# Value copies and patch-cell sorting on ScalarE instead of GpSimd, and a shorter chain for the softmax shifts, in a vision tower on one core

**Profile.** The page is one execution under the profiler, slowest core; times in us unless marked ns, Lnnn a source line. Parts: engine busy times, 40 slices in busy tenths (PEclk is TensorE's granted clock), DMA queues, the critical chain, the costliest instruction groups (busy, mean ns, idle before and its releaser), DMA issues.

```text
span 8247.4 us, 136637 instructions
## 1 busy us (share of the span) xinstructions
PE 7184.2 (87%) x45893; PEld 4177.5 (51%) x45893; DVE 5918.4 (72%) x10839; ACT 4073.6 (49%) x5175; POOL 1224.3 (15%) x989
## 2 busy tenths in 40 slices
PE   4688888899888889988888988888998888899887
PEld 3345555455555445555454555544555554455554
DVE  3667777776777776777777677777767777776776
ACT  1244455554445555445555544555544555554454
POOL 1101111111111110111111011111111111101111
PEclk8789899999999999999999999999999999999998
DMA  2111122122112212211212211221221122122112
GB/s 55 31 35 38 34 44 49 32 49 49 32 38 46 45 35 49 45 35 39 46 35 46 49 38 34 44 49 32 49 49 33 37 46 49 32 49 49 31 39 45
DMA packets 378835, 342.33 MB, mean 42 GB/s; under 512 B 124834, under 2 KB 368486, under 8 KB 377956
## 3 DMA queue, kind: packets, MB, share of 16 engines
q1 hardware_dynamic: 377956, 331.13, 18.3%
HBM read 215.26 MB, written 135.91 MB: 43 GB/s over the span
## 4 chain that ended last, share of the span: by engine, by line
PE 57%; DVE 24%; issue 9%; ACT 6%; POOL 1%; DVEq 1%; PEldq 0%; DMA 0%; ACTq 0%; SPq 0%; POOLq 0%
PE PS L2138 12%; PE PS L1820 7%; PE PS L1847 7%; PE PS L2043 7%; PE PS L1824 4%; PE PS L1810 4%; DVE decays L1386 3%; ACT big L1295 3%; DVE smax L1738 3%; PE PS L1952 2%; PE PS L2141 2%; PE PS L1865 2%; PE PS L1983 2%; DVE gated L1394 2%; DVE gated L1393 2%
## 5 line engine op out<-in xcount | busy, mean ns | idle before, releaser
L1738 DVE TENSOR_REDUCE smax<-PS 128x1 f32<-128x732 f32 (+1 forms) x2338 | 2114.8, 915 | 1202.1 <-PE PS L2141 778.0
L1295 ACT ACTIVATE big<-PS 128x732 f32<-128x732 f32 (+1 forms) x2304 | 1783.0, 777 | 2392.6 <-PE PS L2141 1562.9
L2138 PE MATMUL PS<-big 96*128 96x366 bf16 (+3 forms) x9284 | 2246.8, 337 | 384.9 <-DVE smax L1738 102.7
L2138 PEld LDWEIGHTS PS<-big 96*128 96x128 bf16 (+3 forms) x9284 | 817.3, 105 | 1690.7 <-issue 565.1
L2141 PE MATMUL PS<-negbig,identb 128*128 128x128 bf16 (+4 forms) x5416 | 1169.5, 217 | 0.0
L2043 PE MATMUL PS<-big,V 128*17 128x366 f32 (+1 forms) x9248 | 985.3, 502 | 45.9 <-issue 25.9
L999 POOL TENSOR_SCALAR V<-Vn 128x384 f32<-128x384 f32 x98 | 152.2, 1553 | 4104.7 <-ACT Vn L1187 3682.5
L2141 PEld LDWEIGHTS PS<-negbig,identb 128*128 128x128 bf16 (+1 forms) x5416 | 568.3, 105 | 169.3 <-issue 45.8
L1820 PE MATMUL PS<-xTE,w_in 128*128 128x366 f32 x816 | 353.9, 562 | 102.3 <-DVE smax L1738 87.2
L1295 ACT ACT_TABLE_LOAD x224 | 287.4, 1283 | 131.9 <-issue 109.6
L1952 PE MATMUL PS<-w_out,gated 128*128 128x192 f32 x1224 | 241.0, 363 | 94.0 <-PEq L1942 60.5
(11 more groups left out here) (286 smaller groups left out, 11437.5 us busy)
## 6 DMA issues: line engine op xcount, KB each, us to landing
big<-scr_qk SPq DMA_DIRECT2D x1188, 91.5 KB, 3.9
scr_qk<-decays SPq DMA_DIRECT2D x132, 411.8 KB, 3.3
scr_tok<-hX SPq DMA_DIRECT2D x34, 567.0 KB
scr_emb<-scr_tok SPq DMA_DIRECT2D x35, 546.8 KB
scr_h<-hY SPq DMA_DIRECT2D x33, 576.0 KB, 3.0
hX<-scr_h SPq DMA_DIRECT2D x32, 576.0 KB, 8.3
hX<-scr_base SPq DMA_DIRECT2D x32, 567.0 KB
inner<-scr_emb SPq DMA_DIRECT2D x34, 480.0 KB
```

What stands on the lines that cost most here:

```text
L1295: a.activation(halves(PT[0:w, GH * (n % 2) + hh, :]), pv.wide(job, w), ACT.Exp).then_inc(pv.free(job), 1)
L1738: v.tensor_reduce(smax[0:w, hd, j:j + 1], pv.wide(job, w), AX.XY, ALU.max).then_inc(pv.free(job), 1)
L2138: ins = t.matmul(pv.slot(job)[0:w, c, 0:CW], lhsT=left[0:n_rows, 128 * j:128 * j + w], rhs=right[0:n_rows, c0:c0 + CW], start=True, stop=l ...
```

**Timings so far.**

| | us |
|---|---|
| median of 3 runs | 8249.43 (8246.75 to 8253.58) |
| the profiled execution | 8249.99 |
| span of its trace | 8247.4 |
| PE busy (TensorE matmul) | 7184.2 (87%) |
| PEld busy (TensorE weight load) | 4177.5 (51%) |
| DVE busy (VectorE) | 5918.4 (72%) |
| ACT busy (ScalarE) | 4073.6 (49%) |
| POOL busy (GpSimd) | 1224.3 (15%) |

**Computes.**

```python
h = tokens(x)                                   # (32, 731, 192)
h = h + mamba(layernorm(h))                     # y1 in the kernel
h = h + experts(layernorm(h))                   # y2
h = h + attention(layernorm(h))                 # y2 (q, k, v), the middle, z
h = h + tree(layernorm(h))                      # z

# attention
q, k, v = split(x @ w_qkv)
attn = q @ k.T * SCALE
attn = attn * (1.0 - temperature * eye)
attn = softmax(attn)
out = (attn @ v).reshape(b, n, c) @ w_proj + b_proj
```

**Modification.** The copies of values (`copy_values`) and the sorting of cells become ScalarE activations with the function Copy, at places of their own in the tables of beats: the sorting at beat 64, the copy of heads 0 to 3 at beat 62, of heads 4 to 7 at beat 70, of heads 8 to 11 at beat 5. The GpSimd stream loses them; the memset that puts the row of ones back comes after its last `du`. The shifts of four heads take six VectorE operations instead of nine: the negation writes bfloat16 at once, the rest is formed in one operation, both parts are copied to `shift` in one, and are then added to `smid` one after the other. Only the rounding of that last sum differs.

```diff
--- before.py
+++ after.py
@@ -89,7 +89,7 @@
 Z_TENSOR = [(0, "pv", []), (4, "oT2", ["oT2"]), (7, "aoT", ["aoT0", "aoT1"]), (15, "att0", ["att0"]),
             (15, "att1", ["att1"]), (27, "x4T", ["x4T0", "x4T1"]), (29, "tree", ["tree"]), (33, "coefT", ["coefT"]),
             (37, "out0", ["out0"]), (37, "out1", ["out1"])]
-Z_SCALAR = [(7, "aoT"), (27, "x4T"), (31, "gelu"), (33, "coefT")]
+Z_SCALAR = [(5, "vc2"), (7, "aoT"), (27, "x4T"), (31, "gelu"), (33, "coefT")]
 Z_VECTOR = [(3, "take"), (4, "heads_a"), (4, "heads_b"), (15, "att0"), (15, "att1"), (15, "ln4"), (29, "tree"),
             (32, "coef"), (37, "out")]
 Y2_TENSOR = [(3, "x2T", ["x2T0", "x2T1"]), (4, "route", ["route"]), (9, "hotT", ["hotT"]), (13, "hid0", ["hid0"]),
@@ -102,7 +102,7 @@
              (24, "restk0"), (29, "lastq0"), (31, "lastk0"), (32, "prod1"), (33, "restq1"), (34, "restk1"),
              (39, "lastq1"), (41, "lastk1"), (51, "self")]
 VAL_TENSOR = [(31, "v0", ["v0"]), (61, "v1", ["v1"])]
-VAL_SCALAR = [(31, "v0"), (61, "v1")]
+VAL_SCALAR = [(31, "v0"), (61, "v1"), (62, "vc0"), (70, "vc1")]
 Y1_TENSOR = [(21, "xnT", ["xnT0", "xnT1"]), (25, "xz0", ["xz0"]), (32, "xz1", ["xz1"]), (39, "xz2", ["xz2"]),
              (52, "proj", ["proj"]), (55, "dt0", ["dt0"]), (56, "dt1", ["dt1"]), (57, "dt2", ["dt2"]),
              (58, "Cc", ["Cc"]), (58, "Bc", ["Bc"]), (64, "B15", ["B15"]), (66, "C15", ["C15"]),
@@ -121,7 +121,7 @@
 RES_VECTOR = [(20, "hn")]
 FRONT_TENSOR = [(66, "fb1", ["fb1"]), (66, "fb2", ["fb2"]), (69, "ft0", ["ft0"]), (69, "ft1", ["ft1"]),
                 (72, "ft2", ["ft2"])]
-FRONT_SCALAR = [(66, "fb1"), (66, "fb2")]
+FRONT_SCALAR = [(64, "sort"), (66, "fb1"), (66, "fb2")]
 FRONT_VECTOR = [(69, "ft0"), (69, "ft1"), (72, "ft2")]
 
 
@@ -178,7 +178,7 @@
 LEADIN = Places(merged_jobs(LEADIN_BEAT, Y2_TENSOR, VAL_TENSOR, Y1_TENSOR, GATE_TENSOR), FIRST.turns)
 BODY = Places(merged_jobs(0, Z_TENSOR, Y2_TENSOR, VAL_TENSOR, Y1_TENSOR, GATE_TENSOR, FRONT_TENSOR), [FIRST.turns[k] + LEADIN.turns[k] for k in range(SLOTS)])
 ENDING = Places(all_jobs(Z_TENSOR), [BODY.before[k] + B * BODY.turns[k] for k in range(SLOTS)])
-LEADIN_LINKS = 8
+LEADIN_LINKS = 5
 
 TAIL_STEPS = 1 + 8 * ND
 COUNTS = dict(
@@ -188,7 +188,7 @@
     tail_exp=ND * NG, tail_used=NG, tail_links=NG * TAIL_STEPS, gated_ready=1, y_moments=2, y_rstd=2, x2_ready=6,
     logits_ready=1, exp_ready=1, hot_ready=1, x3_ready=6, selfprod_ready=2, rest_ready=4, parts2_ready=4, split_ready=4,
     y1_links=33, y2_links=7, y1_pool_links=6, y2_pool_links=1, q_parts_out=32, k_parts_out=32, stack_in=192, h_out=16,
-    shift_ready=3, shift_out=48, shift_in=48, self_exp=3, last_exp=1, pv_done=18, pv_taken=3, v_copied=3, ao_ready=3, m_links=30,
+    shift_ready=3, shift_out=48, shift_in=48, self_exp=3, last_exp=1, pv_done=18, pv_taken=3, v_copied=3, ao_ready=3, m_links=21,
     hx_in=16, x4_moments=1, x4_rstd=1, x4_ready=6, tree_ready=1, tree_gelu=1, coef_ready=1, out_stored=32, z_links=17,
     z_pool_links=1, cells_in=192, cells_sorted=1, base_in=16, tok_out=16, tok_moved=16, row_of_ones=1,
 )
@@ -993,18 +993,6 @@
                 g.tensor_tensor(rsY[:, 0, :], rsY[:, 1, :], minus_half, ALU.pow).then_inc(y_rstd, 1)
                 return last
 
-            def copy_values(group):
-
-                heads = slice(GH * group, GH * group + GH)
-                g.tensor_scalar(V[:, :, heads, 0:DH], Vn[:, :, DH * GH * group:DH * GH * (group + 1)]
-                                .rearrange("p j (h d) -> p j h d", d=DH), 1.0, 0.0, ALU.mult, ALU.add).then_inc(v_copied, 1)
-
-            def next_values(places, i):
-
-                for q in range(2):
-                    g.wait_ge(free[places.slot[f"v{q}"]], places.freed(i, f"v{q}"))
-                    g.sem_inc(waits_apart, 1)
-
             def y1_rest(n, pv, link, i=None):
 
                 def du(m):
@@ -1019,21 +1007,19 @@
                 g.wait_ge(delta_ready, at(n, "delta_ready", 3))
                 g.tensor_tensor(du15[:, :, :], dl[:, :, 0:LS], u[:, :, 0:LS], ALU.mult).then_inc(du15_ready, 1)
                 du(1)
-                if i is not None:
-                    sort_cells(i, pv)
                 g.wait_ge(end_ready, at(n, "end_ready", 1))
                 g.sem_inc(waits_apart, 1)
                 g.partition_all_reduce(alive[:, 1:2], alive[:, 0:1], 128, bass.bass_isa.ReduceOp.max).then_inc(alive_ready, 1)
                 du(2)
+                if i is not None:
+                    g.wait_ge(du_ready, at(n, "du_ready", 3))
+                    g.sem_inc(waits_apart, 1)
+                    ones_row(i)
                 for m in range(ND):
                     g.wait_ge(pv.free(f"xz{ND + m}"), pv.freed(f"xz{ND + m}"))
                     g.sem_inc(waits_apart, 1)
                     g.wait_ge(main_ready, at(n, "main_ready", m + 1))
                     g.tensor_tensor(gated[:, m, 0:T2], gated[:, m, 0:T2], zs[:, m, :], ALU.mult).then_inc(gate_ready, 1)
-                    if m == 0 and i is not None:
-                        g.wait_ge(ao_ready, at(i, "ao_ready", 3))
-                        g.sem_inc(waits_apart, 1)
-                        copy_values(1)
                 assert rstd(n, 1, link) == COUNTS["y1_pool_links"]
 
             def z_rstd(n):
@@ -1044,18 +1030,8 @@
                 g.wait_ge(z_pool_links, at(n, "z_pool_links", 1))
                 g.tensor_tensor(rsX[:, 0, :], rsX[:, 1, :], minus_half, ALU.pow).then_inc(x4_rstd, 1)
 
-            def sort_cells(i, pv):
-
-                for job in ("v1", "k1"):
-                    g.wait_ge(pv.free(job), pv.freed(job))
-                    g.sem_inc(waits_apart, 1)
-                g.wait_ge(cells_in, at(i, "cells_in", 192))
-                g.sem_inc(waits_apart, 1)
-                for c, (px, k) in enumerate(((px_cell1, 0), (px_cell1, 1), (px_cell2, 0))):
-                    x = 8 if c == 2 else 7
-                    ins = g.tensor_scalar(px[0:120, :, 64 * k:64 * k + 64].rearrange("p x (r s) -> p r x s", s=8),
-                                          px_raw[c][0:120].rearrange("p r (x s) -> p r x s", x=x), 1.0, 0.0, ALU.mult, ALU.add)
-                ins.then_inc(cells_sorted, 1)
+            def ones_row(i):
+
                 g.wait_ge(cells_sorted, at(i, "cells_sorted", 1))
                 g.sem_inc(waits_apart, 1)
                 g.memset(xTX[KD:KD + 1, 0, :], 1.0).then_inc(row_of_ones, 1)
@@ -1072,22 +1048,12 @@
             assert rstd(0, 2, linked(y2_pool_links, "y2_pool_links", 0)) == COUNTS["y2_pool_links"]
             second = linked(y1_pool_links, "y1_pool_links", 1)
             y1_head(1, second)
-            next_values(LEADIN, 0)
-            copy_values(0)
-            copy_values(1)
             y1_rest(1, View(LEADIN, 0), second)
             with g.Fori(0, B) as i:
-                g.wait_ge(ao_ready, at(i, "ao_ready", 1))
-                g.sem_inc(waits_apart, 1)
-                copy_values(2)
                 z_rstd(i)
                 rstd(i + 1, 2, linked(y2_pool_links, "y2_pool_links", i + 1))
                 link = linked(y1_pool_links, "y1_pool_links", i + 2)
                 y1_head(i + 2, link)
-                next_values(BODY, i)
-                g.wait_ge(ao_ready, at(i, "ao_ready", 2))
-                g.sem_inc(waits_apart, 1)
-                copy_values(0)
                 y1_rest(i + 2, View(BODY, i), link, i)
             z_rstd(B)
 
@@ -1175,6 +1141,12 @@
                     a.wait_ge(pv.full(job), pv.filled(job))
                     a.activation(halves(zs[:, m, :]), pv.wide(job), ACT.Silu).then_inc(pv.free(job), 1)
 
+            def copy_values(group):
+
+                heads = slice(GH * group, GH * group + GH)
+                a.activation(V[:, :, heads, 0:DH], Vn[:, :, DH * GH * group:DH * GH * (group + 1)]
+                             .rearrange("p j (h d) -> p j h d", d=DH), ACT.Copy).then_inc(v_copied, 1)
+
             def values_scalar(n, pv):
 
                 for q, (j0, nj) in enumerate(HALVES):
@@ -1186,6 +1158,15 @@
                     a.wait_ge(pv.full(job), pv.filled(job))
                     a.activation(Vn[:, j0:j0 + nj, :].rearrange("p (b j) d -> p b (j d)", j=2), pv.pairs(job, nj),
                                  ACT.Copy).then_inc(pv.free(job), 1)
+                for group in range(2):
+                    yield f"vc{group}"
+                    for job in ("v0", "v1") if group == 0 else ():
+                        a.wait_ge(pv.free(job), pv.freed(job))
+                        a.sem_inc(waits_apart, 1)
+                    if pv.places is BODY:
+                        a.wait_ge(ao_ready, at(n - 1, "ao_ready", group + 2))
+                        a.sem_inc(waits_apart, 1)
+                    copy_values(group)
 
             def y2_scalar(n, pv):
 
@@ -1229,6 +1210,11 @@
 
             def z_scalar(n, pv):
 
+                yield "vc2"
+                if pv.places is BODY:
+                    a.wait_ge(ao_ready, at(n, "ao_ready", 1))
+                    a.sem_inc(waits_apart, 1)
```

(30 more changed lines are left out.)

**Predicted.** The prediction took VectorE to set the pace from beat 60 on, and TensorE to be the limit at the other shifts. About 6 us saved, 2 given back, 0.3 charged: about 4 us in 32 rounds, so 8120 us, range 8050 to 8205.

**After the run.** The edit saved 2.3% of the run time.

The changed kernel takes 8061.74 us (median of 4 runs, 8051.44 to 8068.52) against 8249.28 us: a ratio of 0.9773, 95% interval 0.9761 to 0.9785, 187.5 us less. The profiled execution took 8060.59 us, with a span of 8058.5 us.

What follows compares the result with a forecast made beforehand.

Steps and rivals of the forecast that it cites:

- The late shifts would fall from 7.4 to about 1.3 us: VectorE's shifts of four heads from beat 60 on: six operations of 0.18 us, about 6 us saved per round.
- The shifts are slow because of GpSimd's products and not by themselves: From beat 60 on: VectorE and GpSimd shut each other out; a cast takes 1.60 us there, 0.18 us with GpSimd idle.
- The products are queued behind the value copy, and would run 5 to 10 us earlier without it: GpSimd's queue: the first four products wait behind a 2.30 us value copy; without it they run some 5 to 10 us earlier.
- About 2 us would be given back where the products land: State-space block: the moved products meet VectorE's scans and products, also without slack; about 2 of their 7 us given back.
- No other term in the sum: Per round, only the shifts' saving, the products' give-back and ScalarE's charge were counted; the other two shift groups gain little.
- ScalarE's added work costs 0.3 us a round: ScalarE: about 0.5 us for a copy, mostly where it waits for TensorE; 0.3 us charged.
- The sum: About 6 us saved, 2 given back, 0.3 charged: net about 4 us in each of 32 rounds, 130 us.
- The way to a slower kernel: Products on VectorE's critical operations, 7 us back; ScalarE's exponentials held 2 us; 3 us lost per round, about 8345 us; slower 0.05.

**Why the prediction of a faster kernel was right, and where its sum was off.**

The main cause of the 187.5 us is a matter of place. Before, GpSimd's queue had a value copy that waits for the values, and behind it four products of about 1.75 us each, which could have run earlier. They ran beside VectorE's shifts, and where both engines have their operands in SBUF, one waited for the other: three shift operations of 0.18 us took 1.6 us each. Moving that one copy behind the products, with nothing else changed, took the kernel from 8251.5 to 8117.4 us. Moving the copies and the sorting to ScalarE with the nine operations kept gave 8079.8 us, and the whole change 8061.7 us.

Point by point:

- *The late shifts would fall from 7.4 to about 1.3 us.* Right: 7.30 us to the next row maximum became 1.19 us, and the stretch around it, from VectorE's scan of 15 columns to its product `x`, lost 6.5 us of 13.7 us. It reached the end of the round because TensorE had been waiting 6.2 us there for the row maximum behind the shifts.
- *The shifts are slow because of GpSimd's products and not by themselves.* Right: with the products elsewhere, nine operations take 1.83 us; with the products in place, six take 4.64 us to the next row maximum, and two of them end 0.04 and 0.05 us behind the end of a product. The Trainium skill, page "GPSIMD Engine Reference", section "Specifications", lists GpSimd's SBUF interfaces as shared with VectorE, with contention for VectorE's instructions with two SBUF inputs or in a mode that uses two ports. The traces agree: before the change a subtraction of two SBUF operands took 1.66 us beside a product, while the row maxima, which read PSUM, took 0.91 us where they ran wholly beside a GpSimd instruction and 0.92 us where GpSimd was idle. Casts with one SBUF operand were held up too (1.60 us); in which mode they ran no trace shows.
- *The products are queued behind the value copy, and would run 5 to 10 us earlier without it.* Right for three of four: with the order alone changed the second, third and fourth started 9.7, 9.5 and 9.2 us earlier, counted from VectorE's first operation on delta (the state-space block's step sizes). The first started 1.6 us and not 19.4 us behind it, 17.8 us earlier, more than forecast. The copy's 2.30 us were themselves mostly such a wait: it ended 0.31 us behind a scan of VectorE, and where the copy of the last four heads stood it took 0.51 us on GpSimd.
- *About 2 us would be given back where the products land.* Mis-sized: 3.5 us. Three products `xtY` of VectorE took 1.57 us each in place of 0.56 us, and an operation on delta 1.53 us in place of 0.92 us. With the four products cut to 8 of their 732 columns in the changed kernel (the rest left out), the stretch from the first delta to the scan of 15 columns fell from 19.98 to 16.49 us, its length before the change (16.51 us), and the kernel to 7948.5 us. ScalarE's copy was in place in that run. So more than half of what the shifts won was lost again to the same shut-out a few microseconds further up.
- *No other term in the sum.* One was missed: the products of the third block also came earlier relative to VectorE's main scans, and met one operation (1.92 us in place of 0.91 us) and not two (2.27 and 2.33 us in place of 0.92 and 0.98 us). The stretch of the main scans, up to the residual, lost 2.2 us, 1.65 us of it in the operations of the first block. With GpSimd's order alone changed these products began still earlier, the operations of the block took 2.6 us less than before and the stretch lost 2.5 us; so this gain too comes with the order of the queue. No run moved these products alone.
- *ScalarE's added work costs 0.3 us a round.* No cost is seen: a copy takes 0.52 us, the sorting 1.55 us, and only the stretch from the first delta to the scan of 15 columns became longer by more than 0.03 us: by 3.5 us here, and by 3.7 us with the copies kept on GpSimd and only the order changed. A small cost hidden under a larger gain is not ruled out.
- *The sum.* Forecast: 6 won, 2 given back, 0.3 charged, which is 3.7 us a round and was rounded up to 4 us and 130 us. Measured: 6.5 won at the shifts and 2.2 at the main scans, 3.5 given back, 0.5 won elsewhere: 5.7 us a round. The time of 8061.7 us is 58 us under the forecast of 8120 us and lies in the range of 8050 to 8205 us, near its lower end. That it lies there at all is partly luck, as the two errors went opposite ways: the missed 2.2 us with only the forecast 2 us given back would have made about 8015 us (an estimate: 1.5 us less in each of 32 rounds).
- *The way to a slower kernel*, in which all four products fall on critical operations: half of it happened, as 3.5 of its 7 us came back. Of its other half, exponentials held up on ScalarE, nothing is seen.

The two parts of the change do not add up: with the copies and the sorting moved alone a round loses 5.3 us, with the shifts shortened alone 4.1 us, with both 5.7 us. Each removes what the other would have removed. What remains open is why the shortened shifts alone also won 1.4 us outside the stretch of the shifts. The granted TensorE clock points to an answer: in the part of the round beyond the state-space block it was 0.957 with the shortened shifts alone, where that part was 0.8 us shorter than before; 0.954 in the changed kernel and with the moves alone (0.5 us shorter); 0.952 with the order alone (0.2 us shorter); and 0.951 before and with the short products (0.1 us shorter). The order of the lengths is that of the clocks, but no run changed the clock alone.

**What to carry to other kernels.**

When an operation on a few elements takes 1.6 us in one place and 0.18 us in another, look at what GpSimd does at that instant before shortening the chain: if the operation ends together with GpSimd's, try the order of GpSimd's queue first. Here moving four lines of it gained as much (134 us) as shortening the chain (133 us), and the whole change gained 188 us and not the sum. In an in-order queue, put work that is ready ahead of work that still waits, and ask beforehand which operations of VectorE it will then meet: here a meeting with a product of about 1.75 us cost VectorE 0.6 to 1.5 us. Test a suspected collision by making the suspect short while keeping its waits.

**What the runs showed of the hardware.**

In these traces the shut-out works in both directions, and the later instruction waits for the whole of the other: a product of 8 columns on GpSimd (0.20 us alone) took 1.63 us behind a scan of VectorE of 1.68 us, and a cast of VectorE over 24 elements (0.18 us alone) took 1.60 us behind a product of 1.77 us. The change left some such meetings in place. In the changed kernel a gate product of GpSimd ran from 3959.12 to 3962.29 us, and VectorE's second main scan, begun at 3960.74 us, took 3.09 us. The same scan took 1.68 us for the first block in that round. The second and third took 3.1 us each as means over the rounds, before and after.

A second thing is in the windows view of the changed kernel (the columns: length, busy us of PE, PEld, DVE, ACT, POOL, granted clock, DMA share, GB/s):

```profile
3914.06:3929.00 14.94, 12.30 (x71) 5.71 (x70) 14.73 (x15) 13.41 (x18) 7.10 (x4) 1.00 0.00 0
3929.00:3933.88 4.88, 1.37 (x7) 0.58 (x6) 4.72 (x5) 3.95 (x7) 2.70 (x2) 0.91 0.00 0
3933.88:3941.15 7.27, 7.13 (x35) 2.73 (x36) 6.46 (x14) 4.70 (x7) 0.00 (x0) 0.59 0.01 2
```

TensorE is granted its full clock while it is busy 12.3 of 14.9 us. Then it is busy for only 1.4 of 4.9 us, with most of a wait of 3.65 us in them, and in the stretch behind that the clock is 0.59 of full speed, a mean that lies between the levels of 1.2 GHz (0.5) and 2.4 GHz (1.0). There eight products with `V` take 1.42 us, where eight of the same took 0.81 us ahead of the wait. So a wait that VectorE causes can cost TensorE busy time a second time behind it: in the stretch of the shifts, 6.5 us shorter than before, TensorE is busy 7.13 of 7.27 us, with 35 instructions that took 5.67 us in the kernel before, in the same stretch at a granted clock of 0.71. With the products cut to 8 columns, where TensorE's longest idle time there is 1.4 us and not 3.5 us, the clock in that stretch is 0.90 and not 0.62, and TensorE is busy 5.5 us and not 7.0 us (means over the rounds). The stretch itself was not shorter for it (7.81 against 7.19 us), so that a cost of this in kernel time is not shown.
